# Fp32 products of ones, padded mixing products and z rows tile by tile in a two-layer AdaLN/LoRA kernel

## The edit

- The products of ones are all fp32 of `ones`, where they were fp32r of `ones_r` except for the first five. Their numbers go from 5, 0, 4, 4, 6, 4 to 6, 1, 2, 6, 4, 3 (before the pack, between first and second layer, behind the second layer, before chunks 0 and 1, before the transpose).
- `kw_sb` and `att_t` get 128 partitions; POOL zeroes both, and the `p_mix` products contract over 128 rows, 120 of which are zero. beta0's small products keep 8 rows. The load of kw waits for the zeros and is issued behind the LoRA A rows.
- z rows: `z_add` has two slots; POOL makes the row of tile t+1 in its step t, and that of tile 0 before step 0. VectorE's `z_rows` and POOL's `z_rows_rest` go.
- `beta5`'s three operations on VectorE move from behind beta0 to behind `rs0`; the low part of a0 moves ahead of `xt_low(second)`.
- The identity copy to `win` slot 1 moves from POOL to ScalarE, behind a0's high part.
- POOL copies all 16 raw mixing blocks in step 1, and makes `b1_lo` in four pieces. In step 2 VectorE does `c1_low` ahead of `w1_low(1)`.

```diff
-        kw_sb = sb("kw_sb", [MK, CH * CH + CH])
+        kw_sb = sb("kw_sb", [P, CH * CH + CH])
-        att_t = sb("att_t", [MK, BATCH])
-        beta0 = sb("beta0", [P, NT])
+        att_t = sb("att_t", [P, BATCH])
+        beta0 = sb("beta0", [P, NT, 1])
-        z_add = sb("z_add", [P, NT, Z0N])
+        z_add = sb("z_add", [P, 2, Z0N])
@@ sync
-            sp.dma_start(kw_sb[:], kw).then_inc(ld_kw, 16)
             load_xt(0)
             for c in W0_ORDER:
                 load_w0(c)
             sp.dma_start(rows_sb[:], ...).then_inc(ld_rows_a, 16)
+            sp.wait_ge(kw_zeroed, 1)
+            sp.dma_start(kw_sb[0:MK], kw).then_inc(ld_kw, 16)
@@ gpsimd
+            pool.memset(kw_sb[:], 0.0).then_inc(kw_zeroed, 1)
+            pool.memset(att_t[:], 0.0).then_inc(att_t_zeroed, 1)
...
-            pool.tensor_copy(win[KIM:KC, 1]..., ident[KIM:KC, KIM:KC]...).then_inc(batch_rows_done, 1)
-            pool.wait_ge(batch_rows_done, 1)
             zero_mix(range(3, NT // UNROLL))
-            def z_rows_rest():
-                ...
+            def z_row(t):
+                after(pool, z0_done, t, -2)
+                pool.tensor_tensor(z_add[:, t.mod(2)], rs0[:], beta0[:, t.n(), :].to_broadcast([P, Z0N]), ALU.mult).then_inc(z_mul_done, 1)
+                after(pool, z_mul_done, t)
+                logits = z_add[:, t.mod(2)].rearrange("p (s n) -> p s n", n=ZS)[:, :, R]
+                pool.tensor_tensor(logits, logits, vrow[:], ALU.add).then_inc(z_add_done, 1)
+                after(pool, z_add_done, t)
+            pool.wait_ge(beta0_done, 1)
+            pool.wait_ge(rs0_done, 1)
+            pool.wait_ge(vrow_done, 1)
+            z_row(Tile(None, 0))
             def step(s):
...
                     pool.tensor_copy(g0s[:, 3 * L0N:K0], beta5[:, s.n(), :]).then_inc(g0_beta_done, 1)
+                    after(pool, g0_beta_done, s)
+                    if (s + 1).live():
+                        z_row(s + 1)
                     if at(s, 1):
                         pool.wait_ge(raw_act_done, 2)
                         pool.wait_ge(mix_zeroed, NT // UNROLL)
-                    if at(s, 1) or at(s, 2):
-                        pool.wait_ge(g0_beta_done, s.c + 1)
-                        for n in range(2 * s.c - 2, 2 * s.c):
+                        for n in range(BT):
                             for b in range(BT):
                                 pool.tensor_copy(*raw_blocks(n, b)).then_inc(mix_rest_done, 1)
-                if at(s, 0):
-                    z_rows_rest()
...
-                    pool.tensor_tensor(b1_lo[:], b1_sb[:], b1_hi[:].bitcast(f32), ALU.subtract).then_inc(b1_lo_done, 1)
+                    for n in range(BT):
+                        a, cols = n // 2, slice(n % 2 * NY, (n % 2 + 1) * NY)
+                        pool.tensor_tensor(b1_lo[:, a, cols], b1_sb[:, a, cols], b1_hi[:, a, cols].bitcast(f32), ALU.subtract).then_inc(b1_lo_done, 1)
+                        pool.wait_ge(b1_lo_done, n + 1)
@@ scalar
             nc.scalar.copy(w0_hi[:, :, 0:Z0N], a0[:]).then_inc(a0_hi_done, 1)
+            act.wait_ge(ident_done, 1)
+            nc.scalar.copy(win[KIM:KC, 1]..., ident[KIM:KC, KIM:KC]...).then_inc(batch_rows_done, 1)
             u_high(first, "b")
@@ vector
             V.tensor_copy(beta0...).then_inc(beta0_done, 1)
-            (three beta5 operations)
-            xt_low(second)
             dve.wait_ge(a0_hi_done, 1)
             V.tensor_tensor(w0_lo[:, :, 0:Z0N], a0[:], ...).then_inc(a0_lo_done, 1)
+            xt_low(second)
             u_low(first, "b")
...
             V.tensor_copy(rs0[:], p_rs0).then_inc(rs0_done, 1)
-            z_rows(FIRST, 1)
+            (three beta5 operations)
             u_low(second, "b")
...
-                    if at(v, 0):
-                        dve.wait_ge(z_add_done, 1)
-                    V.tensor_tensor(z0[:], p_z0, z_add[:, v.n(), :], ALU.add).then_inc(z0_done, 1)
+                    after(dve, z_add_done, v)
+                    V.tensor_tensor(z0[:], p_z0, z_add[:, v.mod(2), :], ALU.add).then_inc(z0_done, 1)
@@ step 2
                     c1_transposed(s + -LAG)
+                    c1_low(s + -LAG)
                     w1_low(1)
-                    c1_low(s + -LAG)
@@ tensor
-            for _ in range(5):
-                mm(p_u[:, 0:P], ones[:], ones[:], start=True, stop=True)
-            pe.wait_ge(ones_r_done, 1)
             def keep_busy(n):
                 for _ in range(n):
-                    mm(p_u[:, 0:P], ones_r[:], ones_r[:], start=True, stop=True)
+                    mm(p_u[:, 0:P], ones[:], ones[:], start=True, stop=True)
+            keep_busy(6)
...
+            keep_busy(1)
             pe.wait_ge(m1_done, 1)
             mm(p_mlp, pack_sb[:, C_W1:C_W1 + P], m1[:], start=True, stop=True).then_inc(u2_mm, 1)
-            keep_busy(4)
+            keep_busy(2)
...
-            keep_busy(4)
+            keep_busy(6)
             after(pe, xt_hi_done, first)
             first_chunk(0)
-            keep_busy(6)
+            keep_busy(4)
             first_chunk(1)
-            keep_busy(4)
+            keep_busy(3)
...
             pe.wait_ge(beta0_done, 1)
+            pe.wait_ge(ones_r_done, 1)
             column_sums(p_rsw0["b"], P, ...).then_inc(rsw0_mm, 1)
```

More of the change, by code:

```diff
@@ L265, in build @@
         beta5_ones, beta5_hi, beta5_lo, beta5_done = sem("beta5_ones"), sem("beta5_hi"), sem("beta5_lo"), sem("beta5_done")
-        eps_done, z_rest_mul, z_rest_done = sem("eps_done"), sem("z_rest_mul"), sem("z_rest_done")
+        eps_done, kw_zeroed, att_t_zeroed = sem("eps_done"), sem("kw_zeroed"), sem("att_t_zeroed")
         rsw0b_done = sem("rsw0b_done")
@@ L458, in _ @@
                 pool.tensor_copy(vact[:, k:k + 1], vall[:, bass.ds(experts[k], 1)]).then_inc(vact_done, 1)
[L459 to L464, removed]
-            pool.wait_ge(batch_rows_done, 1)
-            zero_mix(range(3, NT // UNROLL))
-            def z_rows_rest():
[L470 to L480, removed]
+            zero_mix(range(3, NT // UNROLL))
+            def z_row(t):
[9 more added lines that the diff above has]
+            z_row(Tile(None, 0))
             def step(s):
@@ L570, in _ @@
             nc.scalar.copy(w0_hi[:, :, 0:Z0N], a0[:]).then_inc(a0_hi_done, 1)
+            act.wait_ge(ident_done, 1)
+            nc.scalar.copy(win[KIM:KC, 1].rearrange("k (b g) q -> k b (g q)", g=GROUPS),
+                           ident[KIM:KC, KIM:KC].unsqueeze(2).to_broadcast([BT, BT, GROUPS * NQ])).then_inc(batch_rows_done, 1)
             u_high(first, "b")
@@ L750, in w1_low @@
                                 ALU.subtract).then_inc(w1_lo_done, 1)
[L752 to L760, removed]
             after_dma(dve, xt_loaded, first)
@@ L782, in _ @@
             dve.wait_ge(att_t_mm, 1)
-            V.tensor_copy(att_t[:], p_att).then_inc(att_t_done, 1)
+            dve.wait_ge(att_t_zeroed, 1)
+            V.tensor_copy(att_t[0:MK], p_att).then_inc(att_t_done, 1)
             dve.wait_ge(w0_hi_act, 2)
@@ L786, in _ @@
             dve.wait_ge(beta0_mm, 1)
[L787 to L792, removed]
-            dve.wait_ge(beta5_ones, 1)
-            V.tensor_copy(beta5[:, :, 2], beta5[:, :, 0]).then_inc(beta5_done, 1)
-            xt_low(second)
+            V.tensor_copy(beta0[:, :, 0], p_beta0).then_inc(beta0_done, 1)
             dve.wait_ge(a0_hi_done, 1)
             V.tensor_tensor(w0_lo[:, :, 0:Z0N], a0[:], w0_hi[:, :, 0:Z0N].bitcast(f32), ALU.subtract).then_inc(a0_lo_done, 1)
+            xt_low(second)
             u_low(first, "b")
@@ L807, in _ @@
             V.tensor_copy(rs0[:], p_rs0).then_inc(rs0_done, 1)
-            dve.wait_ge(rs0_done, 1)
-            dve.wait_ge(vrow_done, 1)
-            z_rows(FIRST, 1)
+            dve.wait_ge(beta0_done, 1)
+            V.tensor_copy(beta5[:, :, 0].bitcast(f32r), beta0[:, :, 0]).then_inc(beta5_hi, 1)
+            dve.wait_ge(beta5_hi, 1)
+            V.tensor_tensor(beta5[:, :, 1], beta0[:, :, 0], beta5[:, :, 0], ALU.subtract).then_inc(beta5_lo, 1)
+            dve.wait_ge(beta5_lo, 1)
+            dve.wait_ge(beta5_ones, 1)
+            V.tensor_copy(beta5[:, :, 2], beta5[:, :, 0]).then_inc(beta5_done, 1)
             u_low(second, "b")
@@ L1072, in _ @@
             for b in range(BT):
-                last = mm(p_beta0[by_batch[b]], kw_sb[:, CH * CH:CH * CH + CH],
-                          att_t[:].rearrange("k (t b) -> k b t", b=BT)[:, b, :], start=True, stop=True)
+                last = mm(p_beta0[by_batch[b]], kw_sb[0:MK, CH * CH:CH * CH + CH],
+                          att_t[0:MK].rearrange("k (t b) -> k b t", b=BT)[:, b, :], start=True, stop=True)
             last.then_inc(beta0_mm, 1)
@@ L1264, in step @@
                 if at(s, 2):
-                    pe.wait_ge(b1_lo_done, 1)
+                    pe.wait_ge(b1_lo_done, BT)
             steps(pe, step, 0, NT + 1, 3, 6)
```

4 lines of the change are left out of this document (removed).

## The kernel as it stood

| | us |
|---|---|
| median of three runs | 389.9 (389.09 to 390.74) |
| the profiled execution's own time | 389.76 |
| its span | 388.0 |
| TensorE busy | 376.9 (97%) |
| VectorE busy | 276.4 (71%) |
| ScalarE busy | 121.1 (31%) |
| GpSimd busy | 41.7 (11%) |
| DMA | 63.05 MB, mean 163 GB/s |

### Its profile

How to read it: one execution, slowest core, us unless ns; L and a number is a source line. 1 busy time by engine, 2 the same in 40 slices (tenths; PEclk the granted TensorE clock), 3 DMA queues, 4 the chain that set the end, 5 groups by cost and what they waited for, 6 DMA issues and landing times.

```text
span 388.0 us, 9591 instructions
## 1 busy us (share of the span) xinstructions
PE 376.9 (97%) x3183; PEld 331.3 (85%) x3183; DVE 276.4 (71%) x937; ACT 121.1 (31%) x379; POOL 41.7 (11%) x114
## 2 busy tenths in 40 slices
PE   8999899999999999999999999999999999998986
PEld 7999778888898888888988888889888888887674
DVE  6678997666776676667767767677677666776754
ACT  5266432322333223223332232233322322222211
POOL 2636720000000000000000000000000000000000
PEclk9999999999999999999999999999999999999999
DMA  6765647667777656677776656767766566676631
GB/s 216 256 182 122 161 134 194 175 154 183 162 190 182 141 149 168 153 182 162 190 179 139 157 160 155 187 162 190 180 136 160 160 159 155 139 175 156 164 80 54
DMA packets 71018, 63.05 MB, mean 163 GB/s; under 512 B 4030, under 2 KB 53502, under 8 KB 70872
## 3 DMA queue, kind: packets, MB, share of 16 engines
q1 hardware_dynamic: 70998, 62.82, 64.7%
q10 hardware_dynamic: 2, 0.00, 0.0%
HBM read 45.75 MB, written 16.91 MB: 162 GB/s over the span
## 4 chain that ended last, share of the span: by engine, by line
PE 89%; DVE 5%; DMA 3%; issue 1%; ACT 1%; SPq 1%; DVEq 0%; ACTq 0%
PE p_chy L996 14%; PE p_chy L1002 14%; PE p_chy L997 14%; PE p_u L996 9%; PE p_u L997 8%; PE p_u L1002 8%; PE p_chy L1141 8%; PE p_t L1153 3%; PE p_y L996 2%; PE p_y L1002 2%; PE p_y L997 2%; DMA win<-x_scratch 1%; DMA w_sb<-in_w 1%; PE p_y L1125 1%; PE p_chy L1077 1%
## 5 line engine op out<-in xcount | busy, mean ns | idle before, releaser
L996 PE MATMUL p_u<-w_hi,xt_hi 128*128 128x256 f32 (+1 forms) x256 | 70.5, 302 | 0.8 <-DVE w_lo L729 0.5
L997 PE MATMUL p_u<-w_lo,xt_hi 128*128 128x256 f32 (+1 forms) x256 | 68.1, 292 | 0.0
L835 DVE STREAM_TRANSPOSE c<-p_chy 128x512 f32<-128x512 f32 x32 | 22.9, 716 | 54.2 <-PE p_chy L1141 54.2
L544 ACT CAST u_hi<-p_u 128x256 fp32r<-128x256 f32 x64 | 24.9, 389 | 106.0 <-PE p_u L1002 106.0
L996 PEld LDWEIGHTS p_u<-w_hi,xt_hi 128*128 128x128 f32 x256 | 49.3, 192 | 1.5 <-issue 1.5
L593 ACT CAST g1t_hi<-p_t 112x256 fp32r<-112x256 f32 x32 | 11.9, 373 | 120.7 <-PE p_t L1153 120.7
L997 PEld LDWEIGHTS p_u<-w_lo,xt_hi 128*128 128x128 f32 x256 | 49.4, 193 | 0.0
L996 PE MATMUL p_chy<-w_hi,c_hi 128*128 128x512 f32 x124 | 49.3, 397 | 0.0
L997 PE MATMUL p_chy<-w_lo,c_hi 128*128 128x512 f32 x124 | 48.8, 394 | 0.0
L1002 PE MATMUL p_u<-w_hi,xt_lo 128*128 128x256 f32 (+1 forms) x256 | 43.0, 290 | 0.0
L1002 PEld LDWEIGHTS p_u<-w_hi,xt_lo 128*128 128x128 f32 x256 | 36.6, 190 | 0.0
(11 more groups left out here) (166 smaller groups left out, 761.9 us busy)
## 6 DMA issues: line engine op xcount, KB each, us to landing
win<-x_scratch SPq DMA_DIRECT2D x96, 256.0 KB, 4.4
x_scratch<-x SPq DMA_DIRECT2D x32, 260.0 KB, 2.1
xt_sb<-in_xt SPq DMA_DIRECT2D x32, 256.0 KB, 5.1
x_sb<-in_x SPq DMA_DIRECT2D x32, 256.0 KB, 5.1
out<-y_sb SPq DMA_DIRECT2D x32, 256.0 KB, 4.3
w_sb<-in_w SPq DMA_DIRECT2D x4, 256.0 KB, 4.9
w_sb<-in_w SPq DMA_DIRECT2D x1, 1024.0 KB, 5.9
a_sb<-in_a SPq DMA_DIRECT2D x1, 504.0 KB, 7.0
```

Source lines behind the costliest of these rows:

```text
L544: nc.scalar.copy(u_hi[:, t.mod(4), cols], p_u[:, banks]).then_inc(u_hi_done[half], 1)
L835: V.transpose(c1[:], p_cv).then_inc(c1_tr, 1)
L996: mm(psum, lhs_hi, rhs_hi, start=start and n == 0, stop=False)
L997: mm(psum, lhs_hi, rhs_lo, start=False, stop=False)
```

## Timing with the edit

The kernel now needs 1.1% less time.

The changed kernel takes 385.70 us (median of 4 runs, 385.26 to 385.78), the one before 389.53 on the same chip (389.09 to 390.74, 4 runs). The ratio is 0.9891 with an interval of 0.9874 to 0.9909: 3.8 us won, where the prediction had 385.0 us and a range of 383.4 to 388.9. The profiled execution took 385.73 us with a span of 383.8, against 389.76 and 388.0.

A forecast was written before the change was run, and what follows sets the result against it. TensorE, busy 376.9 of 388.0 us and gapless from 24.67 to 34.6, was taken as the bound, so early gains reach the end. 389.76 - 4.5 (to b0's rounding) - 0.3 (middle stretch) = 385.0 us; range 383.4 to 388.9, forecast's own 383.4 to 386.6.

The forecast's parts named there:

- The level: TensorE's clock, 1.2 GHz until 20.98 us, rises early through fp32 ones over 128 rows: records 0.11 to 0.12 us apart before 8.6.
- "slower" rival: Clock rises only behind the wide products, so longer groups of ones are pure cost: 1.83 us, 391.6 us; chance 0.09.
- Ones: Early waits: an fp32 product takes 0.43 us at the lower level, 0.24 taken at the higher, bounds 0.21 and the whole.
- Loads 0.3 us earlier: Table load moved off the front of SyncE's queue: xt and w0's chunks 0.3 us forward, first cast at 6.7.
- Attention path: VectorE's att_t copy at 10.9 without waiting for TensorE; mixing products start at 11.45 in place of 12.44: 1.0 us.
- Mixing products: The 16 padded records on TensorE run at the higher level, 1.9 us in place of 3.71: 1.8 us won.
- To the first mixing: 22 TensorE products up to 20.98 us go from 0.22 to 0.124 us each: 2.1 us won; first mixing at 19.8.
- Covers: a0's low part ahead of xt's second split and beta5; POOL's copy on ScalarE, needing about 2 of 2.3 us left.
- b0's rounding behind the row copies: ScalarE waits 0.7 us for row copies landing at 21.2, so 4.5 us pass on and not 4.9.
- 24 to 52 us: Middle stretch: POOL's copy run against cheaper w1 splits on VectorE; ends 2 us won and 1.5 lost, 0.3 won taken.
- Every later tile: POOL's z row, some 0.5 us one tile ahead of use, is free if VectorE has slack; nothing reaches the end.
- The port rival: POOL's z row blocks VectorE at the shared SBUF port: 0.1 us a tile, 3.1 us, 388.1 us; chance 0.10.

The follow-up runs named there:

- this part alone: Kernel before with only the new fp32 ones, their numbers and the padded mixing products (table load moved as padding needs): 385.97 us, ratio 0.9897.
- both tiles aligned: Changed kernel with two unused 32-byte tiles, so x_sb and x1 both start at multiples of 64 bytes: 385.38 us, ratio 0.9872.
- both off: Changed kernel with one unused 32-byte tile ahead of x1, so x_sb and x1 are both 32 bytes off: 386.49 us, ratio 0.9896.

## Looking back

### Why the prediction was right

*The level, the forecast's main step:* right, and shown. Ones over the whole array raise it in the first waits (6.85 us; 5.30 with this part alone), the same records over 8 rows don't (22.03 us, and slower than before), those of before with padding raise it at 17.43. That the engine had been occupied from 8.28 on in the trace of before, and nothing rose, was what spoke for the "slower" rival; few rows and fp32r ones had filled these places. The kernel with ones over 8 rows gives it a price: predicted 391.6, measured 392.0 (with the 0.6 us of the reordering already in it). The exact moment of the rise was not worth anything: it lies anywhere from 3.94 to 7.14 us in ten profiles, and nine of them have the first mixing 12.97 to 13.05 us behind the first cast of w0; the tenth is the one in which the level fell again. The conv of the first tile came at 35.44, predicted near 35.3.

*Ones:* 0.22 us a product at the higher level, within the bounds and below the 0.24 taken; the twelve records at 6.64 end by 8.37, where VectorE's split has just ended. Nothing is late.

*Loads 0.3 us earlier:* not seen in this profile, and open. w0 is cast at 7.08 where 6.98 was before, though SyncE issued its chunks from 1.96 on in place of 2.29, with the table out of the way. The thirteen profiles with this order have the cast from 6.47 to 7.49 us, and there is one profile with the old order, so 0.3 us can't be told from this scatter. It matters up to the first mixing, where the landing comes out one for one, but hardly beyond: with z_add as large as before that cast is at 6.47 and the first mixing at 19.45, and b0 is still rounded only at 21.49, behind a wait of 1.08 us for its row copies.

*Attention path:* predicted 1.0 us, got 0.45 (11.99 against 12.44), since w0 didn't come earlier; counted from its cast it is 0.55 us, where the prediction had 0.7 besides the 0.3 of the loads. VectorE's wait of 0.65 us is gone, its copy starts at 11.20 and not 10.9. *Mixing products:* predicted 1.8 us, got 1.9. *To the first mixing:* predicted 2.1, got 2.2. Sum 4.56 us in place of 4.9.

*Covers:* both beta5 copies short (0.20 us) and ScalarE's 1.90 us copy over 1.4 us before it is wanted. *z rows:* 0.25 and 0.20 us on POOL, off VectorE's path.

*b0's rounding behind the row copies:* the mechanism is right, with a wait of 0.62 where 0.7 was put; it comes at 21.69 and not 21.2, so 3.98 us pass on and not 4.5. The 7.0 us of a_sb's row was right (7.10 measured). What was mis-sized is the issue: the prediction took the copies 0.5 us earlier than now, and SyncE issues the second at 14.48 in place of 14.70, 0.2 us earlier. The chain after has it:

```profile
14.48 7.10 DMA b_raw<-b_raw
```

It varies from profile to profile: the same order of issues gave 21.24 with both tiles aligned, with no wait at all, and 22.15 with both off, behind a wait of 1.19 us.

*24 to 52 us:* predicted 0.3 won in sum; between the first x1 and the third the changed kernel gains 0.35 us (26.57 to 46.92 is 20.35, against 20.70), and most kernels with the moves 0.5 to 0.6, so the size is about right, though not by the items. (2 us won and 1.5 us lost here would be 383.3 and 386.8 us by the prediction's own sum, where it has 383.4 and 386.6; nothing hangs on it.) POOL's run of 16 takes 13.07 us, more than twice 5.79, and w1's splits are the gain (1.30 in place of 2.75). What I had not named is TensorE's wait of 1.34 us for POOL at 44.60: the cast of g0s's last columns stands behind b1's four pieces, which take 4.05 us and not 2.40. Moving the pieces behind it handed the wait to VectorE, and the wait was not on the chain to x1.

The Trainium skill ("SBUF — State Buffer", in the section on who interferes with whom) has a VectorE instruction with two SBUF inputs contend with a GpSimd one that reads SBUF; the traces agree, in 13 of 14 kernels. Where b1's low part is one piece, in three kernels, POOL is first (41.00 to 43.41 in the kernel before) and VectorE's second split of w1 ends 1.08 or 1.09 us behind it. In the ten with four pieces whose first one meets that split, VectorE is first (39.77 to 41.07) and POOL's first piece ends 0.59 or 0.60 us behind it. So in the changed kernel that piece takes 1.52 us where the other three take 0.74 to 0.78. In the kernel with b1's low part later nothing of it meets the split: each piece takes 0.72 to 0.77 us and the four together 3.23. Of the 4.05 us in place of 2.40, half is thus the wait for VectorE and half the price of four pieces. The order turned around because POOL now comes from its run of 16 copies: it waits, and not VectorE. A tile view of the changed kernel (min, median and max in ns, then first and last start):

```profile
L508 POOL TENSOR_TENSOR b_lo<-b_sb,b_hi x4: 744/775/1520, 40.1 to 43.4; 112x256 fp32r<-112x256 f32 x4
```

*Every later tile:* 0 predicted, 0.03 us measured, 0.7 us in all. The port rival would have had 0.1 us from the z row; with the z row in place and the old tile size the distance is back at 11.09, so that rival is refuted for the later tiles and what costs is the address of something. The prediction counted operations and missed that a smaller tile moves all behind it.

*The account* of the profiled execution: 4.43 us won at the third tile's x1, 4.40 at the fourth tile's conv, less 0.72 over 24 tiles, plus 0.49 behind them (0.46 of it in the last transfer), is 4.17 at the last conv; with 0.17 us more around the span than before (1.93 against 1.76) that is, but for rounding, 389.76 - 385.73 = 4.03, where the prediction had 4.8. The mechanism was right; two terms were off by size, the rounding of b0 by 0.5 us and the later tiles, put at nothing, by 0.7, of which the end returned 0.5. That the end did so was luck: nothing in the prediction spoke of it.

*Open:* which tile's address costs TensorE 0.03 us, what shortens the last transfer, and what it is in the ones of before that did not raise the level. Those cover 128 rows too, but in fp32r, one record each, fewer and with waits between them; type, number and waits were not separated.

For the last transfer the table has one regularity that I saw only afterwards and did not test: the short ones (13.8, queue near 61.5%) are those in which x1, and y_sb too, start at a multiple of 256 bytes, and those at 32, 64 and 224 beyond are the long ones. But win, which lies behind x1, moves with them: by the tiles' sizes it starts at 128 beyond in the short ones and at 96, 160 or 192 in the long ones. The landings point to win. Its loads take a median of 4.0 or 4.1 us in all eight kernels with the short distance and 4.3 to 4.5 in the six others, while the transfers out of x1 take 2.1 us in all fourteen. The Trainium skill ("DMA: Bandwidth & Descriptors", "How a descriptor splits into AXI transactions") says that a descriptor that starts off a 256-byte boundary has its first transaction start at the boundary below, and that the unused bytes before its start are paid for; no run here shows that at x1, by these 2.1 us. Nor do the loads into x_sb follow their own tile's start: they took 5.1 us from an aligned one before, 4.8 from one 32 bytes off after, and 5.2 from one 32 bytes off with both off.

### What to carry to other kernels

Before adding work to keep TensorE at its higher level, look at how many rows the filler contracts over: here a filler of 8 rows cost its time and raised nothing (392.0 us), and a stretch of 8-row products dropped a level that was already high. Pad such operands with zeros: 16 records took 2.05 us over 8 rows and over 128 at the higher level, 3.78 and 3.78 at the lower. Compare early marks counted from the load that starts them, or the scatter of its landing (1 us here) is taken for an effect. When a stretch is won at the front, follow it down to the first load that does not come forward with it. And a tile whose size changes moves all behind it: keep the allocation fixed when single edits are compared, or 0.5 us of a transfer is taken for an effect of the edit. Where VectorE and POOL both read SBUF at length, ask which starts first; the other one pays.

### What the runs showed of the hardware

- With fp32 ones over the whole array from 1.07 us on, the level rose between 3.94 and 7.14 us in the profiled executions of the ten kernels that have them; the first mixing did not follow it but the landing of w0's first chunk, 12.97 to 13.05 us behind its cast in nine of them.
- The level fell with TensorE fully busy, behind 16 products of 8 rows (clock 0.50 for 3.41 us), in the profiled execution and, by the clock of their spans (0.993), in two of the three other runs.
- The same 62.8 MB took 61.5% of the queue's time in the changed kernel and 66.1, 66.6 and 66.8% with nothing but addresses changed. In all fourteen profiles it is 61.0 to 62.3% for the eight with the short last distance and 64.7 to 66.8% for the other six.
- VectorE's split of w1 and POOL's subtraction for b1 did not overlap in effect: the one that started second ended 1.08 to 1.09 us (VectorE) or 0.59 to 0.60 us (POOL) behind the end of the first, in 13 kernels.
- Four runs of the kernel before spread over 1.65 us, four of the changed one over 0.52.
